# Where in a turn the vector engine clips the ternary weights: all clips moved to in front of the key decay

**Profiler page.** One profiled execution on the slowest core, in us unless ns is written; L12 is line 12 of the kernel. 1 busy time (PEld: TensorE's weight loads), 2 busy tenths in 40 slices (PEclk: granted clock), 3 DMA queues, 4 the chain that ended last, 5 costly groups with the idle time before them and its releaser, 6 DMA issues.

```text
span 977.4 us, 16856 instructions; the slowest of 8 cores (967.8 to 977.4 us)
## 1 busy us (share of the span) xinstructions
PE 843.7 (86%) x4640; PEld 397.7 (41%) x4692; DVE 733.8 (75%) x1447; ACT 508.2 (52%) x854; POOL 161.0 (16%) x196
## 2 busy tenths in 40 slices
PE   2999887887887787813889999999999999999995
PEld 0444444443443444411334444444444444444442
DVE  0026877887797989933688889888898888988882
ACT  1336777877787887811345344353534445343441
POOL 2001222333333333410100000000000000000000
PEclk9999998999898999967989999999999999999999
DMA  8996897887877686494223414343443524323132
GB/s 132 168 236 197 251 241 213 210 198 207 215 232 199 210 218 198 152 227 110 48 56 76 100 52 108 75 99 71 81 108 65 109 57 95 76 64 67 29 80 86
DMA packets 147628, 132.39 MB, mean 135 GB/s; under 512 B 121680, under 2 KB 121808, under 8 KB 146640
## 3 DMA queue, kind: packets, MB, share of 16 engines
q1 hardware_dynamic: 142032, 116.09, 44.7%
q0 software_dynamic: 5504, 15.21, 10.6%
HBM read 108.72 MB, written 12.58 MB: 124 GB/s over the span
## 4 chain that ended last, share of the span: by engine, by line
PE 62%; DVE 14%; issue 10%; DMA 7%; ACT 6%; DVEq 1%; ACTq 0%; SPq 0%; POOL 0%; POOLq 0%
PE pt L624 23%; PE ps L615 22%; PE ps L605 5%; PE ps L470 4%; DVE work L925 3%; PE pt L458 3%; PE ps L458 3%; DVE tern L971 3%; DMA stg<-w1t 2%; DMA xT<-xdm 2%; DVE work L873 2%; DMA xT<-od 2%; PE ps L480 1%; DVE work L936 1%; ACT work L674 1%
## 5 line engine op out<-in xcount | busy, mean ns | idle before, releaser
L615 PE MATMUL ps<-tern,xT 128*128 128x512 fp8e4 x1024 | 229.7, 383 | 17.9 <-DMA xT<-xT 11.5
L615 PEld LDWEIGHTS ps<-tern,xT 128*128 128x128 bf16 x1024 | 100.8, 99 | 142.4 <-issue 24.5
L444 POOL TENSOR_TENSOR work<-work,stg 128x1024 f32<-128x1024 f32 x16 | 38.0, 2374 | 453.0 <-DVE work L1068 453.0
L624 PE MATMUL pt<-tern,vt 128*128 128x512 fp8e4 x512 | 111.8, 379 | 0.0
L1086 DVE SCALAR_TENSOR_TENSOR vt<-ps,scp,stg 128x512 f32<-128x512 f32 x128 | 89.7, 741 | 15.9 <-PE ps L615 15.6
L795 ACT ACTIVATE vt<-vt 128x1024 f32<-128x1024 f32 x64 | 66.0, 1053 | 32.5 <-DVE vt L1086 32.3
L470 PE MATMUL ps<-xT,wts 128*128 128x512 bf16 (+1 forms) x310 | 77.6, 397 | 2.0 <-issue 1.5
L1092 DVE TENSOR_REDUCE sct<-vt 128x1 f32<-128x1024 f32 x64 | 77.4, 1212 | 1.5 <-ACT vt L795 1.2
L952 DVE TENSOR_REDUCE wmp<-stg 128x1 f32<-128x1024 f32 x29 | 34.5, 1210 | 57.0 <-DMA stg<-w1t 57.0
L420 POOL TENSOR_TENSOR work<-vt,work 128x512 bf16<-128x512 bf16 (+1 forms) x40 | 39.9, 996 | 223.7 <-ACT work L727 217.1
L781 ACT ACTIVATE wts<-work 128x1024 f32<-128x1024 f32 x16 | 16.9, 1057 | 112.3 <-DVE work L1033 112.3
(11 more groups left out here) (127 smaller groups left out, 1349.6 us busy)
## 6 DMA issues: line engine op xcount, KB each, us to landing
stg<-w1t SPq DMA_DIRECT2D x64, 512.0 KB, 6.4
stg<-w2t SPq DMA_DIRECT2D x64, 512.0 KB, 5.4
wts<-xtm SPq DMA_DIRECT2D x16, 512.0 KB, 3.6
xT<-xdm POOLq DMA_DIRECT2D x4, 1024.0 KB, 34.6
od<-work SPq DMA_DIRECT2D x32, 128.0 KB, 5.5
out<-work SPq DMA_DIRECT2D x8, 512.0 KB, 3.0
out<-stg SPq DMA_DIRECT2D x8, 512.0 KB, 2.9
tern<-wv POOLq DMA_DIRECT2D x2, 1024.0 KB, 20.2
```

The lines of the kernel that those rows point to most:

```text
L615: mm = pe.matmul(ps[s % 4][:, 0:512], N1T[t % 2][:, c * 128:(c + 1) * 128], tern[:, c * 4096 + s * 512:c * 4096 + (s + 1) * 512], start=(c ...
L624: mm = pe.matmul(ps_z[half], N2F[t % 2][bb][:, c2 % 8 * 128:(c2 % 8 + 1) * 128], tern[:, 32768 + c2 * 1024 + half * 512:32768 + c2 * 1024 ...
```

**Starting point.**

| what | value |
|---|---|
| time, median of 3 runs | 977.47 us (977.41 to 978.12) |
| the profiled execution: own time | 978.89 us |
| its span on the slowest core (core 6) | 977.4 us |
| spans of the 8 cores | 967.8 to 977.4 us |
| PE busy | 843.7 us (86%) |
| DVE busy | 733.8 us (75%) |
| ACT busy | 508.2 us (52%) |
| POOL busy | 161.0 us (16%) |

**Task.**

```python
q = _l2norm((x @ Wq).reshape(Bb, Tt, H, DK))
k = _l2norm((x @ Wk).reshape(Bb, Tt, H, DK))
v = (x @ Wv).reshape(Bb, Tt, H, DV)
alpha = jax.nn.sigmoid(x @ Wg).reshape(Bb, Tt, H, DK)
def step(S, qkva):
    q_t, k_t, v_t, a_t = qkva
    S = a_t[..., None] * S + k_t[..., None] * v_t[:, :, None, :]
    o_t = jnp.einsum('bhkv,bhk->bhv', S, q_t)
    return (S, o_t)
...
def weight_quant(w):
    scale = 1.0 / jnp.clip(jnp.mean(jnp.abs(w)), 1e-05)
    q = jnp.clip(jnp.round(w * scale), -1.0, 1.0) / scale
...
x = _layernorm(x + attention(x, Wq, Wk, Wv, Wg, Wo))
x = _layernorm(x + bitlinear(gelu(bitlinear(x, w1, b1)), w2, b2))
```

**Patch.** In every turn, all clips stand together in front of `key_decay`: the pieces of the turn before but its first, and the first piece of this turn. Before, the last piece of the turn before came at the start, and all but the last piece of this turn at the end. The number of clips is the same.

```diff
             for u in range(NU):
-                jobs = tern_pieces(u - 1)[-1:] + tern_pieces(u)[:-1]
+                jobs = tern_pieces(u - 1)[1:] + tern_pieces(u)[:1]
                 if u == F1 or u == F2:
                     mean_sum(0 if u == F1 else 1)
                 if u == F1 + 1 or u == F2 + 1:
                     limits(0 if u == F1 + 1 else 1)
-                for i in jobs[0:1]:
-                    clip(i)
                 if u >= 0 and has_q(u):
                     score_mask(u)
                 if u + 2 < NU:
@@
                         add_state(u, p)
                         if has_q(u):
                             scale_state(u, p)
+                for i in jobs:
+                    clip(i)
                 if 0 <= u + 1 < NU:
                     key_decay(u + 1)
                 if u >= 0 and has_q(u):
@@
                 if u >= 0 and has_q(u):
                     out_scale(u)
-                for i in jobs[1:]:
-                    clip(i)
                 for i in mean_pieces(u):
                     if i in MEAN_V:
                         mean_v(i)
-            for i in tern_pieces(NU - 1)[-1:]:
+            for i in tern_pieces(NU - 1)[1:]:
                 clip(i)
```

**Predicted.** In attention turns neither TensorE nor the vector engine is full; they hand work to each other, and output matmuls wait for scaled states. 35 us of clips less 12 us back gave +23 us, so 1000 us, range 986 to 1012.

**After the run.** Slower: a run takes 2.9% more time than it did.

| what | before | after |
|---|---|---|
| time, median | 977.8 us (4 runs) | 1007.72 us (4 runs) |
| ratio after / before | | 1.0289, 95% interval 1.025 to 1.0329 |
| the profiled execution: own time | 978.89 us | 1008.46 us |
| its span on the slowest core | 977.4 us (core 6) | 1006.9 us (core 2) |
| PE busy | 843.7 us | 855.1 us |

What follows compares the result with a forecast made beforehand.

Steps and rivals of the forecast that it cites:

- The stretch that TensorE waits for: Attention turns: output matmuls wait for four state blocks around the key decay, 23.6 us of idle, about 1 us per turn.
- The cost of the clips: In front of the key decay: 64 clips at 0.68 us are 43.5 us; a fifth absorbed leaves some 35 us.
- The 0.68 us: Vector engine: time of one clip that nothing slows, as long as the key decay at 311.01.
- The share absorbed: First turn of each head: no output matmuls wait there, so about a fifth of the 43.5 us is absorbed.
- The relief: Score mask and scan: clips held 20.8 us of the chain between 290 and 425 us; 12 us counted back.
- The sum of 23 us: Whole kernel: 35 us clip cost less 12 us counted back, +23 us, so 1000 us.
- The way to the other side: Attention turns: clips at 0.68, not 1.02 us, save 21 us; states stay hidden, near 968 us; chance of faster 0.10.

**Why the prediction held, and which of its steps did not.**

**The cause.** The prediction said that the clips would move from a stretch where the vector engine has time to spare into the one for which TensorE's output matmuls wait, and that this makes the kernel slower, by 23 us to 1000 us. It took 1007.72 us, 30 us more than before. The main cause is this one: clips in front of the last two blocks of state hold up the output matmuls. The idle time before these matmuls grew from 25.0 to 45.6 us between turns 9 and 39. It is shown by position alone, with the same clips in the same list: in front of the key decay 1007.72 us, directly behind it, but still in front of the last two blocks, 1008.22 us, behind the last block 991.93 us, behind the clamp of the norms and the query decay too 980.17 us. The kernel before took 977.87 us beside the first three runs and 978.75 us beside the last. And by dose: with each clip done twice in the place of the change the kernel took 1063.62 us, and the same wait was 87.8 us.

**The stretch that TensorE waits for.** The prediction had it as the four blocks of state, with the next gates, scores and keys behind them. That held, but the stretch is longer. With the clips behind all states, 14 us of loss were left, in the waits for the query decay and the clamp behind them: the scores waited 13.6 us instead of 1.1, the key-value products 23.0 instead of 15.3. The stretch that TensorE waits for does not end with the last state, but with the query decay. With the clips behind the query decay the scores waited 1.1 us again and the loss was gone. In the changed kernel this second part hardly shows (3.3 us before the scores).

**The cost of the clips: 64 at 0.68 us, less a fifth that is absorbed, 35 us.** The 0.68 us held: 687 ns in the mean. The share absorbed did not hold as it was reasoned. The first turn of a head was to take its clips for nothing, as no output matmuls wait there. With 10 clips moved in those turns alone, the kernel took 981.65 us, 0.42% more than before (0.27 to 0.57): one clip was hidden, a second cost 0.4 to 0.8 us. In the changed kernel itself the six first turns with clips lost nothing with one clip, 0.4 to 0.8 us with two and 0.9 to 1.3 us with three. What a clip costs depends on how many stand together, and in turns 9 to 25 with one or two of them the changed kernel lost 6.8 us for 25 clips, in the turns with two or three 21.0 us for 38. A second clip for each piece cost 56 us more for 64 clips, so 0.87 us each, and nothing was absorbed.

**The relief: 12 of the 20.8 us that clips held in the chain of waits come back.** The relief was real on the vector engine: its busy time fell by 18.4 us, a clip from 1.01 to 0.69 us, GpSimd's subtraction on line 395 from a median of 1.48 to 1.04 us. But what was freed lies in front of the score mask and the scan, and turned there into 25.2 and 37.9 us of waiting. No run gives the 12 us by itself. With the clips out of every path, behind the query decay, the kernel was no faster than before (1.0015, 0.9983 to 1.0048), which may speak for less than 12 us, though waits for staged weights of 21.3 us stand in that run too.

**The step that was missing: the clock.** The sum counted idle time alone. Between turns 9 and 39 the kernel lost 27.8 us: 18.4 us of idle time and 9.4 us because the 1526 recorded matmuls took longer, at a granted clock of 0.88 instead of 0.92. 9.2 us of busy time were added in the gate matmuls, the first large group behind the lengthened wait: in a turn with three clips, right behind a wait of 2.44 us, seven took 3.19 us at 0.50, the 1.2 GHz level; right behind a first turn of a head, with no such wait, eight took 1.89 us at 1.00. Before, 7 of 28 groups of gate matmuls ran wholly or mostly at half clock, after, 15 of 28. With the clips behind the last state the clock was 0.92 again, with clips doubled 0.84. The Trainium skill says of this, in "TensorE: Matmul & The Clock Gate", Part 1, that activity of the array releases the throttle and idleness brings it back; this trace agrees in that the groups at half clock became more where that wait grew. So idle time and clock both came of one change. The sum of 23 us had 4.6 us more of idle time than the 18.4 measured and none of the 9.4 of the clock: two errors of opposite sign, which in part cancelled, and so some luck in how near the time came.

**The way to the other side: faster clips, and turns with three pieces that win, 968 us.** The vector time saved was as large as said there, 64 clips at 0.69 instead of 1.01 us, about 21 us; it was saved where the vector engine then waited. The turns with three pieces lost most: the last 13 turns, nearly all of them such, lost 21.0 of the 27.8 us.

**What to carry to other kernels.**

An engine that is 75% busy can have places in its queue where work is nearly free and places where it costs its full length, so a filler job (work that no one waits for in that round) belongs behind the last operation for which the other engine waits in that round, here the query decay, not behind the one that shows the largest wait. Count what stands between the filler and the next release, for every waiter, and look at the clock too: here a wait of TensorE that grew by 20.6 us came with 9.4 us more in slower matmuls. It is no fixed price, as with the clips behind the last state TensorE's three waits summed to 11 us more than before and the clock was the same 0.92. Moving a filler out of the way of the compute can delay what it frees, here probably the staging buffers, and bring up the next limit.

**What the runs showed of the hardware that was not expected.**

Where they overlap, the clip and GpSimd's operations slow each other. In the kernel before, two clips at 289.05 took 2.52 us, where they need 2 x 0.68 us by themselves, and GpSimd's subtraction on line 395, which overlapped them, took 1.49 us instead of 1.04. With the clips elsewhere both kept to 0.69 and 1.04 us. The Trainium skill calls this, in "SBUF — State Buffer", SBUF: two separate sides, an exclusive lock on a port pair which the vector engine and GpSimd share, held for a whole instruction. The undisturbed times of the two clips and the subtraction add up to 2.40 us, near the 2.52 measured, but GpSimd's product on line 420 also ran beside the first clip for 0.52 us, so the fit is a rough one. The collision moved about 21 us of vector time, 64 clips at 1.01 instead of 0.69 us. No run shows what that is worth by itself; the kernel with it (977.87 us) was faster than the one without it that had the clips behind the last state (991.93 us), so the order of the queue counted for more.
